# Two weighted sums of a recurrence formed by TensorE instead of VectorE

## The chip, the cores and the metric

The kernel runs on one Trainium2 chip, on all 8 of its cores (two dies of four). Each core works on four images of a batch of 32, 192 channels by 64 x 64 positions, as two pairs. The metric is the device time of the slowest core in microseconds (us). The kernel before takes 2687.63 us, the median of 3 runs (2686.43 to 2689.42).

In what follows TensorE is PE in the rows, VectorE is DVE, ScalarE is ACT, GpSimd is POOL and SyncE is SP.

## The reference

Four layers follow each other: a convolution with batch statistics, a Fourier mixing layer, a recurrence layer, and a Fourier layer again. The change is in the third, a recurrence over the 4096 positions in both directions. Its step, which the kernel computes with two scans and one of maxima:

```python
def step(carry, kv_t):
    p, q, o = carry
    kt, vt = kv_t
    no = jnp.maximum(o, u + kt)
    A = jnp.exp(o - no)
    Bw = jnp.exp(u + kt - no)
    y = (A * p + Bw * vt) / (A * q + Bw)
    no2 = jnp.maximum(w + o, kt)
    A2 = jnp.exp(w + o - no2)
    B2 = jnp.exp(kt - no2)
    return ((A2 * p + B2 * vt, A2 * q + B2, no2), y)
```

Keys, values and a sigmoid gate are products of the group-normalised input with 192 x 192 matrices; the outputs of the two directions are added, multiplied by the gate, normalised over the channels, multiplied by one more matrix and added to the input. All is fp32.

## The kernel before

The recurrence layer (`wkv_layer`) puts the 2 x 192 channels of a pair of images on three tiles of 128 partitions (`TILES`), and cuts the 4096 positions into 8 blocks of 512 (`STEPS`, `T`). A *unit* u is one tile, one step and one direction: 48 units (`UNITS`) for each pair, 16 for each tile. Even units run forwards, odd ones backwards, so that the first 8 units of a tile visit each block for the first time (*first visits*) and the last 8 visit each again (`second(u)`).

VectorE's loop, in the order of its code, does for each unit: the carries, the scan of maxima of the next unit (`top_scan`, L1705), the values (`own_value`, L1726), the gap of the next unit (`top_gap`, L1711), the scan of the lower sums (`past_scan(i, u, 0)`, L1733), `divide(u - 2)` (L1749), the scan of the upper sums, on second visits `join(u - 2)` (L1756), then `fractions(u)`: one instruction over both sums, `past * exp(bonus) + own`, 1024 columns, into `ratio` (L1739). On second visits `gating(u - 2)` (L1764) multiplies by the gate. ScalarE turns the gap into weights (`exps`, L1468 to L1473), copies keys and values out of the product banks (`copy`, L1460), takes the reciprocal of the lower sums as Ln and Exp (`invert`, L1478 and L1480, one unit behind), evaluates the gates (`gates`, L1488, with a table load ahead and one behind), and issues the stores of finished chunks of h (`store_h`, L1495). TensorE forms keys and values two units ahead, and the gates (`product`, L1590 to L1594); a product for an outer tile is two matmuls, one for the middle tile is one 128-wide and two 64-wide ones.

Every engine runs its instructions in the order of its code and waits at semaphores; each loop over units is written out, so nothing is reordered. Of the eight banks of PSUM four (`BANKS`) hold products, two statistics (`stat_ps`) and two results (`out_ps`). Chunks of h lie in 10 slots (`SLOTS`), each reused when its store has landed.

The *final* work of a pair, in frames of five units for each of 8 blocks (`FRAME`, `final`), normalises over channels and applies the last matrix: two statistics (L1626, L1628), their square and variance (L1516, L1521, L1788, L1791), deviations (L1502, L1509, L1524), three results (`result` on TensorE, `final_result` on VectorE, L1773 to L1779). For the first pair it runs beside the recurrence of the second; for the second pair its first steps lie in units 44 to 47 (`EARLY`), and the rest stands alone at the end of the layer, called the tail here. SyncE issues the other transfers in order: the x of the next pair once products are made (`load_x`, L1366), then h and x again for each block and the store of results, and, after all products of the second pair are made, half of the next layer's input (L1421) ahead of the second pair's h (`load_h`, L1375).

## Time and profile before

| | |
|---|---|
| median of 3 runs | 2687.63 us |
| profiled execution | 2695.63 us, span of its slowest core (core 0) 2693.8 us |
| spans of the other cores | 2668.4 to 2687.1 us |
| granted TensorE clock, mean over a core | 0.859 to 0.868 |
| busy in the span of core 0 | PE 1993.1 us (74%), DVE 2107.2 us (78%), ACT 1626.9 us (60%) |

The page below is of core 0. In its second part the span is cut into 40 equal slices, each digit a busy share in tenths.

```profile
span 2693.8 us, 62835 instructions; the slowest of 8 cores (2668.4 to 2693.8 us)
...
PE   3899999999999999558584646444676563875765
PEld 2899999999999855357272211121211121255553
DVE  5888989999999347564844999998999999665554
ACT  4988999999999422144340666555657565525432
...
PEclk9889999999999989788686867776888786988777
DMA  8766666666666512530445000121121214760135
```

The recurrence layer lies between about 1460 and 2371 us, slices 22 to 35. A PEclk of 9 means that the clock was granted at nine tenths of full speed on the mean over the slice. In the timelines a row has its start, its length (summed where a row stands for several), the engine, the line, the operation with its tiles, the shape and a count; what stands in square brackets is idle time of the engine before it and what ended it. One fp32 matmul appears as two records (x2) whose modelled ends overlap, so the distance between starts tells its cost.

### The profile page before, as it was taken

The page shows a single profiled execution, that of the slowest core. Times are in us where ns is not written, and L with a number is a line of the kernel's source. Part 1 is how long each engine was busy: PE and PEld are TensorE (multiplying, and loading weights), DVE is VectorE, ACT ScalarE, POOL GpSimd, SP SyncE. Part 2 cuts the span into 40 slices and gives each one's busy share as a digit, 9 for nine tenths or more (in the row PEclk, how much of TensorE's full clock was granted, in tenths as well). Part 3 has the DMA queues.
Part 4 walks back from the last instruction along what each step waited for, and adds up shares of the span by engine and source line. Part 5 has one row for each costly group of instructions (what it writes and reads, how often), then busy time and mean ns, then how long its engine had stood idle before and what let it go on. Part 6 is the DMA issues. An engine that isn't in the chain of part 4 may idle for free. (4 is left out here: it accounts for less than half of the span.)

```text
span 2693.8 us, 62835 instructions; the slowest of 8 cores (2668.4 to 2693.8 us)
## 1 busy us (share of the span) xinstructions
PE 1993.1 (74%) x26252; PEld 1429.2 (53%) x26252; DVE 2107.2 (78%) x4484; ACT 1626.9 (60%) x2493; POOL 401.4 (15%) x915
## 2 busy tenths in 40 slices
PE   3899999999999999558584646444676563875765
PEld 2899999999999855357272211121211121255553
DVE  5888989999999347564844999998999999665554
ACT  4988999999999422144340666555657565525432
POOL 2443444444444100010000000000000000000000
PEclk9889999999999989788686867776888786988777
DMA  8766666666666512530445000121121214760135
GB/s 271 235 218 224 235 235 237 237 238 237 235 237 235 183 63 94 163 101 1 152 165 177 0 22 13 59 77 52 35 71 66 75 50 147 250 190 1 59 129 164
DMA packets 117163, 379.84 MB, mean 141 GB/s; under 512 B 10256, under 2 KB 23184, under 8 KB 114064
## 3 DMA queue, kind: packets, MB, share of 16 engines
q1 hardware_dynamic: 109968, 363.24, 40.2%
q10 hardware_dynamic: 6912, 12.59, 1.2%
q8 instruction: 207, 3.39, 0.5%
q14 instruction: 76, 0.62, 0.1%
HBM read 312.44 MB, written 63.36 MB: 140 GB/s over the span
## 5 line engine op out<-in xcount | busy, mean ns | idle before, releaser
L273 ACT ACTIVATE stat_patches<-stat_patches,stat_shift,stat_rstd 128x384 f32<-128x384 f32 x1024 | 635.3, 692 | 88.0 <-POOL stat_shift L259 87.7
L412 DVE BATCH_NORM_STATS2 stat_raw<-stat_patches 64x6 f32<-64x384 f32 x1024 | 489.6, 535 | 24.5 <-DMA stat_patches<-patches 24.4
L302 PE MATMUL stat_conv_ps<-stat_patches,held 128*64 128x64 f32 x12288 | 420.8, 226 | 7.8 <-ACT stat_patches L273 4.0
L302 PEld LDWEIGHTS stat_conv_ps<-stat_patches,held 128*64 128x64 f32 x12288 | 391.0, 141 | 13.3 <-ACT stat_patches L273 5.0
L319 PE MATMUL stat_gram_ps<-stat_y 128*128 128x129 f32 x2048 | 301.5, 291 | 0.0
L319 PEld LDWEIGHTS stat_gram_ps<-stat_y 128*128 128x128 f32 x2048 | 252.0, 193 | 17.7
L1468 ACT ACTIVATE wkv_own<-wkv_gap,wkv_col 128x512 f32<-128x512 f32 x96 | 69.2, 721 | 264.5 <-DVE wkv_gap L1711 259.0
L279 ACT ACTIVATE stat_y<-stat_conv_ps 128x384 f32<-128x384 f32 x256 | 218.3, 853 | 12.4 <-PE stat_conv_ps L302 11.8
L446 DVE COPY stat_y<-stat_conv_ps 128x384 f32<-128x384 f32 x256 | 211.1, 825 | 7.4 <-PE stat_conv_ps L302 7.4
L257 POOL TENSOR_TENSOR stat_rstd<-stat_var,stat_half 128x8 f32<-128x8 f32 x128 | 213.2, 1665 | 10.7
L1733 DVE TENSOR_TENSOR_SCAN wkv_past<-wkv_own,wkv_past,wkv_gap 128x512 f32<-128x512 f32 x168 | 214.6, 1278 | 0.0
L324 PE MATMUL stat_gram_ps<-stat_y 128*64 128x65 f32 x2048 | 175.9, 230 | 0.0
L323 PE MATMUL stat_gram_ps<-stat_y 128*64 128x64 f32 x2048 | 175.8, 230 | 0.0
L1008 PE MATMUL f_vec_ps<-f_planes,f_conv 64*64 64x256 f32 x768 | 88.6, 577 | 95.7 <-DVE f_again L1197 60.9
L323 PEld LDWEIGHTS stat_gram_ps<-stat_y 128*64 128x64 f32 x2048 | 140.3, 139 | 31.6
L1590 PE MATMUL wkv_job_ps<-held,wkv_wk 128*128 128x512 f32 x96 | 64.2, 756 | 105.3 <-ACT wkv_kvg L1488 49.4
L324 PEld LDWEIGHTS stat_gram_ps<-stat_y 128*64 128x64 f32 x2048 | 140.2, 139 | 0.0
L1590 PE MATMUL wkv_job_ps<-held,wkv_wr 128*128 128x512 f32 x96 | 64.8, 763 | 98.0 <-ACT wkv_kvg L1488 76.9
L1705 DVE TENSOR_TENSOR_SCAN wkv_top<-wkv_col,wkv_top,wkv_kvg 128x512 f32<-128x512 f32 x96 | 123.3, 1285 | 5.4 <-ACT wkv_kvg L1460 5.1
L1739 DVE SCALAR_TENSOR_TENSOR wkv_ratio<-wkv_past,wkv_col,wkv_own 128x1024 f32<-128x1024 f32 x96 | 123.0, 1281 | 1.8
L74 POOL TENSOR_TENSOR f_gn_rstd<-f_gn_var,f_gn_half 128x3 f32<-128x3 f32 x4 | 3.4, 850 | 782.4 <-DVE f_gn_sq L87 782.4
L1590 PE MATMUL wkv_job_ps<-held,wkv_wv 128*128 128x512 f32 x96 | 66.1, 777 | 71.1 <-ACT wkv_kvg L1460 71.1
(269 smaller groups left out, 4063.8 us busy)
## 6 DMA issues: line engine op xcount, KB each, us to landing
stat_patches<-patches SPq DMA_DIRECT2D x256, 768.0 KB, 4.6
f_again<-after SPq DMA_DIRECT2D x24, 768.0 KB, 5.7
held<-after SPq DMA_DIRECT2D x20, 768.0 KB, 8.6
after<-wkv_h ACTq DMA_DIRECT2D x48, 256.0 KB, 2.0
wkv_h_again<-after SPq DMA_DIRECT2D x16, 768.0 KB, 5.9
after<-f_again SPq DMA_DIRECT2D x12, 768.0 KB, 5.6
out<-f_again SPq DMA_DIRECT2D x12, 768.0 KB, 6.5
held<-L_toeplitz SPq DMA_DIRECT2D x1, 6144.0 KB, 24.6
```

The lines of the kernel that those rows point to most:

```text
L257: pool.tensor_tensor(rstd[:, d % 2, :], var[:, :], half[:, :], ALU.pow).then_inc(scale_steps, 1)
L273: ins = act.activation(at, at, ACT.Relu, bias=shift[:, n // 2 % 2, k:k + 1], scale=rstd[:, n // 2 % 2, k:k + 1])
L279: act.activation(to, of, ACT.Copy).then_inc(read_act, 1)
L302: ins = pe.matmul(conv_ps[64 * image:64 * image + 64, b % BANKS, PATCHES * c:PATCHES * (c + 1)], toeplitz[:, CHUNK * (s % CHUNKS) + GROUP ...
L319: ins = pe.matmul(bank[:, 0:2 * B3 + 1], here[:, n, 0:2 * B3], here[:, n, B3:CH + 1], start=(n == 0), stop=(n == PATCHES - 1), skip_group_ ...
L323: pe.matmul(bank[0:64, CORNER:CORNER + B3], a, a, start=False, stop=(n == PATCHES - 1), skip_group_check=True)
L324: ins = pe.matmul(bank[64:128, CORNER:CORNER + B3 + 1], c, here[:, n, 2 * B3:CH + 1], start=False, stop=(n == PATCHES - 1), skip_group_che ...
L412: ins = dve.bn_stats(raw[:, s % 2, image * JOBS + g, :], patches[0:64, s % BUFFERS, image, GROUP * g:GROUP * (g + 1), :].rearrange("p c n ...
L446: dve.tensor_copy(to, of).then_inc(read_dve, 1)
L1590: pe.matmul(bank, w[:, BLOCK[t, t], :], of(t), start=True, stop=False)
L1705: dve.tensor_tensor_scan(flip(d, top[:, d, BODY[d]]), col[:, MINUS_DECAY, t:t + 1].to_broadcast([P, T]), flip(d, k[:, c * T:(c + 1) * T]), ...
L1733: dve.tensor_tensor_scan(flip(d, past[:, d, which, :]), flip(d, own[:, u % 3, which, SHIFTED[d]]), flip(d, gap[:, u % 2, :]), past[:, d, w ...
```

## The change

The two weighted sums are formed in two new banks of TensorE (`frac_ps`). For the lower sums of every unit, and for the upper sums of second visits, TensorE adds two fp32 matmuls of 128 x 512: one of a diagonal matrix holding exp(bonus) with `past`, one of the identity with `own`. ScalarE's Ln reads the lower sums from the bank, and `divide` of a second visit reads the upper sums from the other. VectorE's `fractions` remains for the upper sums of first visits, 512 columns. `invert`, `divide`, `join`, `gating` and `store_h` come one unit earlier relative to the scans than they did. The products have three banks instead of four, statistics and results share three (`final_bank`), the gates are formed and read in three groups for each tile instead of two, and h has 9 slots instead of 10. The identity is loaded at the start, and VectorE makes three diagonals of it.

```diff
-    BANKS = 4
-
-    SLOTS = STEPS + 2
+    BANKS = 3
+    GATE_PRODUCTS = {6: (0, 1), 7: (2,), 8: (3,), 9: (4, 5), 10: (6,), 11: (7,)}
+    GATE_READS = {8: (0, 1, 2), 10: (3, 4, 5), 12: (6, 7)}
+
+    SLOTS = STEPS + 1
...
-        stat_ps = ps("stat_ps", [P, 2, 512])
-        out_ps = ps("out_ps", [P, 2, 512])
+        frac_ps = ps("frac_ps", [P, 2, 512])
+        final_ps = ps("final_ps", [P, 3, 512])
+        small_ps = final_ps[:, 0, 0:2 * TILES]
...
+        def final_bank(i, b, n):
+            return final_ps[:, (5 * (i * STEPS + b) + n) % 3, :]
...
+            sp.dma_start(ident[:, :], par["ident"]).then_inc(par_in, 16)
...
             def invert(i, u):
                 below = ratio[:, u % 3, 0, :]
-                act.wait_ge(fraction, i * UNITS + u + 1)
-                act.activation(below, below, ACT.Ln).then_inc(inverse, 1)
+                act.wait_ge(frac_made, fractions_made(i, u, 0))
+                if u >= 3:
+                    act.wait_ge(folded, i * folds(UNITS) + folds(u - 3) + 1)
+                act.activation(below, frac_ps[:, 0, :], ACT.Ln).then_inc(inverse, 1)
...
                 for v in range(-1, UNITS + 2):
-                    if v == UNITS - 1 and i + 1 < pairs:
-                        normalise(i + 1)
...
-                    if 1 <= v <= UNITS:
-                        invert(i, v - 1)
+                    if 0 <= v < UNITS:
+                        invert(i, v)
+                        t, r = divmod(v, 2 * STEPS)
+                        if r in GATE_READS:
+                            gates(i, t, GATE_READS[r])
+                    if v == UNITS - 1 and i + 1 < pairs:
+                        normalise(i + 1)
...
-                    if v >= 3 and second(v - 3):
-                        store_h(i, v - 3)
-                store_h(i, UNITS - 1)
+                    if v >= 2 and second(v - 2):
+                        store_h(i, v - 2)
...
             def result(i, b, t):
-                m = b * TILES + t
-
-                pe.wait_ge(out_ready, i * BLOCKS + max(m - 1, 0))
-                channels(out_ps[:, m % 2, :], wo, t, lambda s: h_again[:, b % 2, s, :]).then_inc(out_made, 1)
+                if t == 0:
+                    pe.wait_ge(out_ready, i * BLOCKS + b * TILES)
+                elif t == 1:
+                    pe.wait_ge(squared, i * 2 * STEPS + 2 * b + 2)
+                else:
+                    pe.wait_ge(var_ready, i * 2 * STEPS + 2 * b + 1)
+                channels(final_bank(i, b, 2 + t), wo, t, lambda s: h_again[:, b % 2, s, :]).then_inc(out_made, 1)
 
             def statistic(i, b, which):
                 if which == 0:
                     pe.wait_ge(h_again_in[b % 2], (i * STEPS // 2 + b // 2 + 1) * 16)
-                    pe.wait_ge(var_ready, i * 2 * STEPS + 2 * b)
...
+                if i * STEPS + b:
+                    pe.wait_ge(out_ready, i * BLOCKS + (b - 1) * TILES + which + 1)
...
+            def fractions(i, u):
+                t, s, d, c = unit(u)
...
+                for which in range(2 if second(u) else 1):
+                    pe.wait_ge(sums, i * 4 * UNITS + 4 * u + 3 + which)
+                    if which == 0:
+                        if i or u:
+                            pe.wait_ge(inverse, i * 2 * UNITS + 2 * u - 1)
...
+                    pe.matmul(frac_ps[:, which, :], past_diag[:, t, :], past[:, d, which, :], start=True, stop=False)
+                    pe.matmul(frac_ps[:, which, :], ident[:, :], own[:, u % 3, which, BODY[d]], start=False, stop=True)\
+                        .then_inc(frac_made, 1)
...
                     t, r = divmod(v, 2 * STEPS)
-                    for n in {6: (0, 1), 7: (2, 3), 9: (4, 5), 10: (6, 7)}.get(r, ()):
-                        product(i, gate_job(t, n), wr, t, GATES[n])
+                    if v == AHEAD and i + 1 < pairs:
+                        gn.mix_stats(pe, i + 1, small_ps)
                     if before is not None and v < FINAL_UNITS:
                         final(before, v)
                     if i == pairs - 1 and v >= EARLY:
                         final(i, v - EARLY)
+                    fractions(i, v)
+                    for n in GATE_PRODUCTS.get(r, ()):
+                        product(i, gate_job(t, n), wr, t, GATES[n])
...
             def fractions(i, u):
...
-                dve.scalar_tensor_tensor(out=ratio[:, u % 3, :, :], in0=past[:, d, :, :], scalar=col[:, PAST, t:t + 1],
-                                         in1=own[:, u % 3, :, BODY[d]], op0=ALU.mult, op1=ALU.add).then_inc(fraction, 1)
+                dve.scalar_tensor_tensor(out=ratio[:, u % 3, 1, :], in0=past[:, d, 1, :], scalar=col[:, PAST, t:t + 1],
+                                         in1=own[:, u % 3, 1, BODY[d]], op0=ALU.mult, op1=ALU.add).then_inc(fraction, 1)
 
             def divide(i, u):
...
+                if second(u):
+                    dve.wait_ge(inverse, i * 2 * UNITS + 2 * u + 2)
+                    dve.wait_ge(frac_made, fractions_made(i, u, 1))
+                    dve.tensor_tensor(over, frac_ps[:, 1, :], ratio[:, u % 3, 0, :], ALU.mult).then_inc(folded, 1)
+                    return
...
+                    for t in range(TILES):
+                        ins = dve.tensor_scalar(past_diag[:, t, :], ident[:, :], col[:, PAST, t:t + 1], None, ALU.mult)
+                    ins.then_inc(diagonals, 1)
...
                     past_scan(i, u, 0)
-                    if u >= 2:
-                        divide(i, u - 2)
+                    if u >= 1:
+                        divide(i, u - 1)
                     past_scan(i, u, 1)
-                    if u >= 2:
-                        join(i, u - 2)
-                    fractions(i, u)
-                    if u >= 2:
-                        gating(i, u - 2)
+                    if u >= 1:
+                        join(i, u - 1)
+                    if not second(u):
+                        fractions(i, u)
+                    if u >= 1:
+                        gating(i, u - 1)
...
-                    divide(before, UNITS - 2)
                     divide(before, UNITS - 1)
```

What stands in a row on VectorE, second visits of the first tile, one whole unit. In the kernel before:

```order
L1697 COPY wkv_top<-wkv_top 128x1
L1719 COPY wkv_own<-wkv_own 128x2
L1705 SCALAR_TENSOR_TENSOR wkv_top<-wkv_col,wkv_top,wkv_kvg 128x512
L1726 TENSOR_TENSOR wkv_own<-wkv_own,wkv_kvg 128x512
L1711 TENSOR_TENSOR wkv_gap<-wkv_top,wkv_kvg 128x512
L1733 SCALAR_TENSOR_TENSOR wkv_past<-wkv_own,wkv_past,wkv_gap 128x512
L1749 TENSOR_TENSOR wkv_ratio<-wkv_ratio 128x512
L1733 SCALAR_TENSOR_TENSOR wkv_past<-wkv_own,wkv_past,wkv_gap 128x512
L1756 TENSOR_TENSOR wkv_h<-wkv_h,wkv_ratio 128x512
L1739 SCALAR_TENSOR_TENSOR wkv_ratio<-wkv_past,wkv_col,wkv_own 128x1024
L1764 TENSOR_TENSOR wkv_h<-wkv_h,wkv_kvg 128x512
```

The same unit in the changed kernel:

```order
L1743 COPY wkv_top<-wkv_top 128x1
L1767 COPY wkv_own<-wkv_own 128x2
L1751 SCALAR_TENSOR_TENSOR wkv_top<-wkv_col,wkv_top,wkv_kvg 128x512
L1774 TENSOR_TENSOR wkv_own<-wkv_own,wkv_kvg 128x512
L1757 TENSOR_TENSOR wkv_gap<-wkv_top,wkv_kvg 128x512
L1783 SCALAR_TENSOR_TENSOR wkv_past<-wkv_own,wkv_past,wkv_gap 128x512
L1799 TENSOR_TENSOR wkv_ratio<-wkv_frac_ps,wkv_ratio 128x512
L1783 SCALAR_TENSOR_TENSOR wkv_past<-wkv_own,wkv_past,wkv_gap 128x512
L1810 TENSOR_TENSOR wkv_h<-wkv_h,wkv_ratio 128x512
L1818 TENSOR_TENSOR wkv_h<-wkv_h,wkv_kvg 128x512
```

The instruction over 1024 columns is gone, and the division (L1799) reads a bank and belongs to the unit before, no longer to the one before that.

TensorE in units 43 to 46 of the second pair, in the changed kernel (`wkv_wr` is the last gate product, `wkv_final_ps<-wkv_h_again` the first statistic of the second pair's first block):

```order
L1612 MATMUL wkv_job_ps<-held,wkv_wr 128x512
L1614 MATMUL wkv_job_ps<-held,wkv_wr 128x512
L1685 MATMUL wkv_frac_ps<-wkv_past,wkv_past_diag 128x512
L1686 MATMUL wkv_frac_ps<-wkv_own,wkv_ident 128x512
L1685 MATMUL wkv_frac_ps<-wkv_past,wkv_past_diag 128x512
L1686 MATMUL wkv_frac_ps<-wkv_own,wkv_ident 128x512
L1654 MATMUL wkv_final_ps<-wkv_h_again,wkv_ones 128x512
L1656 MATMUL wkv_final_ps<-wkv_h_again,wkv_ones 64x512 x2
L1685 MATMUL wkv_frac_ps<-wkv_past,wkv_past_diag 128x512
L1686 MATMUL wkv_frac_ps<-wkv_own,wkv_ident 128x512
```

Before, only the gate products and the final work stood there, the last gate product in unit 42; now the sums of unit 45 stand behind the statistic, and the last gate product behind the sums of unit 43.

## Rows read from the trace of the kernel before

**Rows 1.** Windows of core 0: stretch, length, busy us (instructions), PEclk, DMA share, GB/s.

```profile
1640.00:1800.00 160.00, 84.36 (x156) 28.51 (x154) 158.70 (x215) 101.50 (x171) 0.00 (x0) 0.75 0.07 26
1866.00:2226.00 360.00, 239.08 (x521) 75.72 (x521) 356.50 (x490) 236.88 (x390) 0.00 (x0) 0.84 0.17 56
```

**Rows 2.** Groups of VectorE in the recurrence layer: count | busy us, mean ns | idle.

```profile
L1739 DVE SCALAR_TENSOR_TENSOR wkv_ratio<-wkv_past,wkv_col,wkv_own 128x1024 f32<-128x1024 f32 x76 | 97.4, 1281 | 1.4
...
L1775 DVE SCALAR_TENSOR_TENSOR wkv_x_again<-wkv_out_ps,wkv_col,wkv_x_again 128x512 f32<-128x512 f32 x24 | 18.0, 751 | 0.8
...
L1788 DVE SCALAR_TENSOR_TENSOR wkv_spread<-wkv_spread,wkv_stat_ps 128x512 f32<-128x512 f32 x16 | 10.9, 682 | 13.5 <-ACT wkv_spread L1521 13.5
```

**Rows 3.** Timeline of VectorE, a first visit: start us, us, engine, line.

```profile
1651.55 0.14 DVE L1697 COPY wkv_top<-wkv_top 128x1 f32<-128x1 f32 x1
...
1654.12 1.28 DVE L1733 TENSOR_TENSOR_SCAN wkv_past<-wkv_own,wkv_past,wkv_gap 128x512 f32<-128x512 f32 x1
...
1657.21 1.28 DVE L1739 SCALAR_TENSOR_TENSOR wkv_ratio<-wkv_past,wkv_col,wkv_own 128x1024 f32<-128x1024 f32 x1
...
1658.41 0.14 DVE L1697 COPY wkv_top<-wkv_top 128x1 f32<-128x1 f32 x1
```

**Rows 4.** Timeline of VectorE, a second visit.

```profile
1687.40 0.15 DVE L1697 COPY wkv_top<-wkv_top 128x1 f32<-128x1 f32 x1
...
1695.32 0.14 DVE L1697 COPY wkv_top<-wkv_top 128x1 f32<-128x1 f32 x1
```

**Rows 5.** Timeline of TensorE: three 128-wide matmuls, two middle-tile products.

```profile
1792.58 1.91 PE L1592 MATMUL wkv_job_ps<-held,wkv_wr 128*128 128x512 f32 x2
...
1795.52 1.02 PE L1592 MATMUL wkv_job_ps<-held,wkv_wr 128*128 128x512 f32 x2
...
1796.38 1.02 PE L1590 MATMUL wkv_job_ps<-held,wkv_wr 128*128 128x512 f32 x2
...
1677.98 1.12 PE L1590 MATMUL wkv_job_ps<-held,wkv_wr 128*128 128x512 f32 x2
...
1680.04 1.12 PE L1590 MATMUL wkv_job_ps<-held,wkv_wr 128*128 128x512 f32 x2
```

**Rows 6.** Timeline of ScalarE in one first visit.

```profile
1647.38 0.72 ACT L1468 ACTIVATE wkv_own<-wkv_gap,wkv_col 128x512 f32<-128x512 f32 x1 [2.34 <-DVE wkv_gap L1711]
...
1651.27 0.63 ACT L1480 ACTIVATE wkv_ratio<-wkv_ratio 128x512 f32<-128x512 f32 x1
```

**Rows 7.** Windows of core 0: granted clock where TensorE is busy, in two layers.

```profile
1880.00:1890.00 10.00, 9.20 (x22) 3.45 (x22) 9.96 (x14) 7.87 (x14) 0.00 (x0) 1.00 0.01 2
...
200.00:210.00 10.00, 10.00 (x188) 9.30 (x190) 8.31 (x29) 8.14 (x13) 4.23 (x9) 0.81 0.61 198
```

**Rows 8.** Timeline between the two pairs of images.

```profile
1846.64 2.59 DVE L1797 TENSOR_SCALAR held<-held,wkv_gn_rstd,wkv_gn_shift 128x512 f32<-128x512 f32 x2
...
1856.14 0.69 DVE L1749 TENSOR_TENSOR wkv_ratio<-wkv_ratio 128x512 f32<-128x512 f32 x1 [6.90 <-ACT wkv_ratio L1480]
...
1866.19 1.28 DVE L1705 TENSOR_TENSOR_SCAN wkv_top<-wkv_col,wkv_top,wkv_kvg 128x512 f32<-128x512 f32 x1 [1.50 <-ACT wkv_kvg L1460]
```

**Rows 9.** Timelines of SyncE's queue and TensorE, end of the second pair.

```profile
2236.03 0.36 SPq L1386 DMA_DIRECT2D after<-wkv_x_again  x1
...
2240.03 0.36 SPq L1421 DMA_DIRECT2D held<-after  x1
...
2255.67 2.08 PE L1626 MATMUL wkv_stat_ps<-wkv_h_again,wkv_ones 128*128 128x512 f32 x2 [28.17 <-DMA wkv_h_again<-after]
```

**Rows 10.** DMA issues from 2238 to 2253: count, KB each, us to landing.

```profile
held<-after SPq DMA_DIRECT2D x1, 3072.0 KB, 12.1
```

**Rows 11.** Timeline of TensorE in the last blocks.

```profile
2340.30 1.13 PE L1590 MATMUL wkv_out_ps<-wkv_h_again,wkv_wo 128*128 128x512 f32 x2 [1.58 <-DVE wkv_kvg L1775]
...
2351.58 1.13 PE L1590 MATMUL wkv_out_ps<-wkv_h_again,wkv_wo 128*128 128x512 f32 x2 [1.58 <-DVE wkv_kvg L1775]
```

**Rows 12.** Window of the last blocks, columns as in rows 1.

```profile
2310.00:2320.00 10.00, 8.42 (x24) 2.81 (x22) 5.91 (x10) 5.85 (x8) 0.00 (x0) 1.00 0.99 324
```

78 lines of the change are left out of this document (45 added, 33 removed).

## The prediction

> **What bounds the kernel now.** I read the page first for where the changed layer lies, then the windows, the groups by line, one unit of each kind in the timeline, and the places where engines wait. The windows [rows 1] show that in the recurrence layer VectorE is the bound: it is busy 158.70 of 160 us and 356.50 of 360 us, TensorE 84 and 239 us, ScalarE 102 and 237 us. What VectorE sheds there comes off the time as long as the others keep up. A first visit takes 1658.41 - 1651.55 = 6.86 us on VectorE [rows 3], a second visit 1695.32 - 1687.40 = 7.92 us [rows 4]. Outside this layer nothing is touched.
>
> **1. The instruction over both sums.** It is recorded with 1281 ns [rows 2], and the next starts 1658.41 - 1657.21 = 1.20 us after it [rows 3]. Second visits (24 in each pair, 48 in all) lose it whole: 48 x 1.20 = 57.6 us. First visits keep 512 columns of it. The nearest rows of this form over 512 columns take 682 and 751 ns [rows 2], so they save 0.60 or 0.53; I take 0.60, since nothing in a bank is read here: 48 x 0.60 = 28.8 (25.4 at the other end). Sum -86.4. The division of second visits now reads a bank. The old one shows 0.69 [rows 8], the two forms with a bank operand 0.68 and 0.75 [rows 2]: 0 to +3 for 48, I take +1.5. New unit lengths: 6.26 and 6.72 us.
>
> **2. Do the sums arrive in time?** The chain is lower scan, two matmuls, Ln, Exp, division in the next unit; it was two units long. In a first visit the lower scan ends 1654.12 + 1.2 - 1651.55 = 3.8 us into the unit [rows 3]. At the full clock two 128-wide matmuls start 1796.38 - 1795.52 = 0.86 apart [rows 5], so the sum costs 1.72 and is there at about 5.6. ScalarE begins the weights of the next unit 2.7 us into a unit (1647.38 against a unit start of 1644.69) and ends its reciprocal 4.5 us later [rows 6], at 7.2. The division stands at 6.26 + 3.8 = 10.1: 2.9 us to spare. In a second visit the upper sum follows at about 7.3 and is wanted at 10.5. So no wait without final work. In the second pair TensorE's queue is in order and the final work stands ahead of the sums: in the frame position with result and statistic 3.8 us more, covered once by this slack and by the longer unit (VectorE's own final work).
>
> **3. Does TensorE keep up?** For one pair at the full clock: 48 outer products at 1.72 and 24 middle ones at 1680.04 - 1677.98 = 2.06 [rows 5] are 132 us, the 72 new sums (24 + 2 x 24) at 1.72 are 124, together 256; VectorE now needs 24 x 6.26 + 24 x 6.72 = 312. The final work is 8 x 9.70 (11.28 less 1.58 idle [rows 11]) = 78, which makes 334 in the second pair. VectorE's second pair ran from 1846.64 [rows 8] to about 2236.03 [rows 9] plus five units of 7.9, 429 us; less 43 and less the idle time of point 4 it is 376. So TensorE is 82% and 89% loaded, if its clock is at the upper level. Where it was busy 9.20 of 10 us the clock was 1.00 [rows 7]; the 0.75 and 0.84 of the layer [rows 1] come with a TensorE that idles for half of the time. More work should raise it, so it mends itself. For short lags (a matmul at 1.2 GHz is recorded with 1.91 instead of 1.02 [rows 5]) I take +5, between 0 and +15.
>
> At this place a page speaks against the change. The granted clock was 0.81 at 200 to 210 us, in the dense first layer [rows 7], and 1.00 elsewhere. The Trainium skill, page "TensorE: Matmul & The Clock Gate", section "Seeing it yourself", says that dense matmuls on three or more cores of a die can have a current limiter hold that die at 13/16 of full speed. By that rule, which the 0.81 agrees with only for a part of that layer, TensorE would be the bound; it is in the first rival.
>
> **4. Between the pairs.** After 1846.64 VectorE waits 6.90 us for reciprocals that stand behind ScalarE's normalisation, and 1.50 us for a key copy [rows 8], with two short waits 8.9 in all. Now the last reciprocal stands ahead of the normalisation, only one unit is left to divide, and TensorE comes there busy, so the first keys take 1.7 instead of about 3.7. ScalarE's normalisation of the rest still delays the second unit's keys: about 1.4 of idle stays. -7.5 (bounds -9 and -3).
>
> **5. The tail.** Blocks follow each other in 2351.58 - 2340.30 = 11.28 us, with TensorE waiting 1.58 for a result to be read [rows 11]. With three shared banks the third result waits only for the variance; the statistic takes over the wait for that read, but with a result's time in between. TensorE's 9.70 bound the block: 7 x 1.58 = -11. But each of the first blocks moves four transfers of 768 KB, 3.1 MB; in 9.70 us that is 324 GB/s, just what the DMA gave at 0.99 share [rows 12]. I give back 3 of a possible 11: -8. The first block also starts with a busy TensorE instead of a slow one, two products at 1.9 less: -3 (0 to -4).
>
> **6. The h of the second pair comes late.** SyncE issues the 3072 KB load for the next layer once the last results are stored (2236.03 to 2240.03 [rows 9]) and all products are made; only behind it goes the first h, and the first statistic started at 2255.67 after 28.17 us of waiting [rows 9], which cost nothing. Let E be the end of unit 42 (2236). The last gate product now stands behind the sums of unit 43: 3.8 + two sums of 1.72 + 1.72 = E + 9 at the full clock, E + 12 at the lower level, instead of E + 4. The load lands 12.1 later [rows 10], h about 3.5 after it (2255.67 - 2252.1), at E + 24 to E + 28. Behind the waiting statistic are the sums of unit 45, behind them Ln, Exp, and ScalarE's weights of unit 47. The division of unit 45 is due at E + 3 x 6.72 + 3.8 = E + 24; it needs the statistic at the low clock (3.9), a sum (1.7 to 3.4) and 1.3 for Ln and Exp. Stall 6 to 13 us: +10.5, as unit 46 and 47 each still pass TensorE and ScalarE one after the other.
>
> **7. The rest.** One DMA issue (0.36 [rows 9]) and three short VectorE instructions at the start, less than the 2.59 for 4096 columns [rows 8]: +1 (0 to 2). With 9 slots of h the second unit of a tile needs the store of the tile's last chunk, issued one unit before: +1 (0 to 4). ScalarE's two more table loads for each tile lie in its free 40% [rows 1], nothing.
>
> Sum: -86.4 + 1.5 + 5 - 7.5 - 8 - 3 + 10.5 + 1 + 1 = -85.9. The profiled execution took 2695.63 (span 2693.8) and would take 2609.7; it stands 8.0 above the median of 2687.63, so the median becomes 2601.7, say 2602.
>
> **Rivals.**
> A. TensorE becomes the bound. If the clock stays at the 0.75 and 0.84 of rows 1, it needs 256 / 0.75 + 334 / 0.84 = 739 us for the two pairs, VectorE 312 + 376 = 688: +51 and without my +5, so about 2648; at 0.81 throughout 728, about 2637. For it: pauses remain in units 12 and 13 of a tile. Against it: the clock of 1.00 at 92% busy.
> B. The shorter chain doesn't close beside the final work: the division waits 1 us in each of 43 units, +43 - 5: 2640. For it: in-order TensorE carries 3.8 us of final work in one unit and middle-tile products of 2.06. Against it: 2.9 us to spare, and the lag is worked off in the next unit.
> C. Slower than before: TensorE's clock stays under the point where 590 us of its work at full speed fills the 785 us that the two pairs take now, 0.75. At 0.70 it is 843: +58 over now, less the gains of points 4 and 5: about 2730. For it: the mean of 0.75 in a stretch of the first pair, and now every unit waits for TensorE. Against it: that mean is of an engine half idle.
> D. h isn't late, since the load is quicker or the reciprocals of unit 45 have room: no +10.5, about 2591.
>
> **How the numbers follow.** Forecast 0.62 (its own range 2590 to 2618), A 0.11, B 0.12, C 0.04, D 0.11. The range of 2586 to 2642 holds the forecast, most of B and D and the mild half of A. 0.2% of the time, 5 us, is about what a measurement of this kernel tells from no change. Only C is slower, and a mild form of it could be no change: faster 0.94, same 0.02, slower 0.04.
>
> **What would show it.** Right: the group over 1024 columns gone, 48 instructions over 512 columns left; units of 6.3 and 6.7 us in the first pair with VectorE at 99%; a granted clock near 1.0 in the second pair; the wait of VectorE between the pairs under 2 us; a wait of TensorE for h of 6 us or more in unit 45 and VectorE idle behind it; tail blocks of 9.7 to 10.7 us. Wrong: VectorE waiting for Exp or for the sums in every unit (B), TensorE busy all the time with a clock under 0.85 (A, C), or a division in unit 45 without a wait (D). If VectorE's idle in the two pairs exceeds 25 us outside unit 45, point 2 or 3 was wrong.

## The result and the profile after

The changed kernel took 2620.6 us, the kernel before beside it 2687.0 us: a ratio of 0.9753, 95% interval 0.9733 to 0.9772, so 66.4 us less. The forecast was 2602 us, range 2586 to 2642. Direction and mechanism held; the gain was 19 us smaller than summed, and the time lies 3 us outside the forecast's own narrower range of 2590 to 2618. The median of 2620.6 counts one execution in which the cores of one half of the chip ran at a lower clock than the others; all numbers from here on leave such executions out, and the changed kernel's median is then 2620.0.

The page of the changed kernel, its head and three rows of its second part (the slowest core is now core 1):

```profile
span 2618.2 us, 64475 instructions; the slowest of 8 cores (2597.6 to 2618.2 us)
...
PE 2169.2 (83%) x26828; PEld 1505.3 (57%) x26828; DVE 2027.6 (77%) x4439; ACT 1641.1 (63%) x2505; POOL 399.8 (15%) x915
...
PE   2899999999999999585675779888898977785765
DVE  5899999999999546565665699999999996665554
PEclk9999999999999989897778799999999998987777
```

TensorE is busy for 176 us more than on the page of before, VectorE for 80 us less, and in slices 24 to 33, which lie in the recurrence, the clock's digit is 9, where it was 6 to 8. The windows of core 1 (columns as in [rows 1]) say the same:

```profile
1480.00:1640.00 160.00, 137.93 (x323) 48.89 (x322) 157.65 (x229) 113.40 (x191) 0.00 (x0) 0.96 0.04 14
1640.00:1800.00 160.00, 131.91 (x305) 52.26 (x304) 156.35 (x234) 114.72 (x183) 0.85 (x1) 0.98 0.22 78
1800.00:2160.00 360.00, 322.90 (x791) 117.41 (x792) 347.72 (x510) 259.60 (x418) 0.00 (x0) 1.00 0.17 61
```

In the two pairs TensorE is busy 84% and 90% of the time (forecast 82 and 89) at a clock of 0.96 to 1.00 (0.75 and 0.84 in [rows 1]); VectorE is still the engine that is nearly always busy. The groups of VectorE in the layer by line and shape (count | busy us, mean ns | idle before them and what ended it), which answer to [rows 2] (the group over 1024 columns is counted there from 1640 us on only, in the whole layer it had 96 instructions):

```profile
L1789 DVE SCALAR_TENSOR_TENSOR wkv_ratio<-wkv_past,wkv_col,wkv_own 128x512 f32<-128x512 f32 x48 | 36.1, 752 | 1.6
...
L1799 DVE TENSOR_TENSOR wkv_ratio<-wkv_frac_ps,wkv_ratio 128x512 f32<-128x512 f32 x48 | 32.1, 668 | 10.1 <-PE wkv_frac_ps L1686 10.1
L1803 DVE TENSOR_TENSOR wkv_h<-wkv_ratio 128x512 f32<-128x512 f32 x48 | 32.0, 668 | 5.2 <-DMA after<-wkv_h 5.2
```

The group over 1024 columns is gone. What is left of it, 48 instructions over 512 columns, takes 752 ns, not 682. The division of second visits reads a bank in 668 ns (L1799), as long as the division of first visits takes without one (L1803), so the bank costs nothing. L1803 writes its result into a slot of h and so has to wait until the slot's last store has landed (the expectations below call it "the end product of a second visit"; in the code it belongs to first visits). Two new waits stand at the ends of the rows: 10.1 us for the sums in the bank, 9.4 of it in the last units, and 5.2 us for stores of h (L1803), 4.8 to 8.2 us over the eight cores.

**Where the time went, by stage.** The spans between these points were read on all eight cores; the table has the median core: A from the layer's first scan of maxima (L1751, before L1705) to the second pair's first, B from there to the last such scan, C from there to the first result of the last pass (L1828, before L1773), D from there to its last statistics.

| kernel | A | B | C | D | time, us |
|---|---|---|---|---|---|
| before | 371.1 | 402.6 | 18.9 | 89.4 | 2687.0 |
| changed | 328.8 | 373.1 | 26.8 | 85.9 | 2620.0 |
| changed, once more | 328.8 | 373.6 | 27.5 | 82.3 | 2618.4 |

A and B differ by under 5 us between the cores, C by up to 5.0, D by up to 6.7, while the point at which a core reaches the layer differs by up to 28 us (1458.9 to 1487.0 before). That is why the table tells what a single time of the slowest core can't. It also goes with the profiled execution of before being 8 us long: its slowest core 0 came to the layer at 1487.0, the median core at 1467.2, and was no slower in A and B. From A to D the sums are -42.3, -29.5, +7.9 and -3.5 (-7.1 in the second profile). The forecast by the same points was -77.9 - 7.5 = -85.4 for A and B together (points 1, 3, 7 and 4), +7.5 for C (points 5 and 6), -8 for D. So C is as forecast, and 13.6 us are missing in the two pairs, 1 to 4.5 us in the last pass.

**A second visit.** Timeline of VectorE in the changed kernel (start us, us), where two joins (L1810) and the gatings (L1818) behind them stand:

```profile
1552.75 0.66 DVE L1810 TENSOR_TENSOR wkv_h<-wkv_h,wkv_ratio 128x512 f32<-128x512 f32 x1
1553.45 0.69 DVE L1818 TENSOR_TENSOR wkv_h<-wkv_h,wkv_kvg 128x512 f32<-128x512 f32 x1
1554.06 0.15 DVE L1743 COPY wkv_top<-wkv_top 128x1 f32<-128x1 f32 x1
...
1559.73 0.67 DVE L1810 TENSOR_TENSOR wkv_h<-wkv_h,wkv_ratio 128x512 f32<-128x512 f32 x1
1560.43 0.69 DVE L1818 TENSOR_TENSOR wkv_h<-wkv_h,wkv_kvg 128x512 f32<-128x512 f32 x1
```

The gating starts 0.70 us after the join whose output it reads. Before, the sums' instruction stood between the two:

```profile
1578.18 0.67 DVE L1756 TENSOR_TENSOR wkv_h<-wkv_h,wkv_ratio 128x512 f32<-128x512 f32 x1
1578.76 1.28 DVE L1739 SCALAR_TENSOR_TENSOR wkv_ratio<-wkv_past,wkv_col,wkv_own 128x1024 f32<-128x1024 f32 x1
1579.96 0.68 DVE L1764 TENSOR_TENSOR wkv_h<-wkv_h,wkv_kvg 128x512 f32<-128x512 f32 x1
```

The join then cost 0.58. So a second visit shed the 1.20 us of [rows 3] and pays 0.12 more for its join: 6.85 us against 7.92 [rows 4], a saving of 1.07. A first visit takes 6.33 us instead of 6.86, a saving of 0.53, since the short sum fills 0.67 us of the old 1.20:

```profile
1501.95 0.75 DVE L1789 SCALAR_TENSOR_TENSOR wkv_ratio<-wkv_past,wkv_col,wkv_own 128x512 f32<-128x512 f32 x1
1502.62 0.15 DVE L1743 COPY wkv_top<-wkv_top 128x1 f32<-128x1 f32 x1
```

**The new stall.** Timelines of SyncE's queue, TensorE and VectorE of the changed kernel at the end of the second pair, which answer to [rows 9]:

```profile
2150.82 0.36 SPq L1407 DMA_DIRECT2D after<-wkv_x_again  x1
2160.83 0.36 SPq L1442 DMA_DIRECT2D held<-after  x1
2161.30 0.43 SPq L1396 DMA_DIRECT2D wkv_h_again<-after  x1
...
2176.21 2.07 PE L1654 MATMUL wkv_final_ps<-wkv_h_again,wkv_ones 128*128 128x512 f32 x2 [10.28 <-DMA wkv_h_again<-after]
...
2183.52 0.69 DVE L1799 TENSOR_TENSOR wkv_ratio<-wkv_frac_ps,wkv_ratio 128x512 f32<-128x512 f32 x1 [7.71 <-PE wkv_frac_ps L1686]
```

SyncE issues the 3 MB early load 10 us after the result's store (the prediction: E + 9, E being that store), h right behind it; h is there 14.9 us later, and TensorE, which holds the sums of unit 45 behind the statistic, has stood still for 10.28 us. VectorE idles 7.71 us for that sum, then 1.72 for the next one.

### The profile page after: what moved, and what is told of

It reads as the page before. It is cut to its first block and busy times, and to the rows that moved or that the text cites. A ratio compares the mean times of both kernels' runs of the same rounds, so it can differ in the third digit from the quotient of the medians.

```text
span 2618.2 us, 64475 instructions; the slowest of 8 cores (2597.6 to 2618.2 us)
## 1 busy us (share of the span) xinstructions
PE 2169.2 (83%) x26828; PEld 1505.3 (57%) x26828; DVE 2027.6 (77%) x4439; ACT 1641.1 (63%) x2505; POOL 399.8 (15%) x915
## 5 line engine op out<-in xcount | busy, mean ns | idle before, releaser
L302 PE MATMUL stat_conv_ps<-stat_patches,held 128*64 128x64 f32 x12288 | 414.9, 225 | 7.1 <-ACT stat_patches L273 4.9
L302 PEld LDWEIGHTS stat_conv_ps<-stat_patches,held 128*64 128x64 f32 x12288 | 385.6, 139 | 12.2 <-ACT stat_patches L273 5.8
L257 POOL TENSOR_TENSOR stat_rstd<-stat_var,stat_half 128x8 f32<-128x8 f32 x128 | 212.9, 1663 | 10.7
L1685 PE MATMUL wkv_frac_ps<-wkv_past,wkv_past_diag 128*128 128x512 f32 x288 | 160.5, 640 | 62.3 <-DVE wkv_past L1783 62.2
L1686 PE MATMUL wkv_frac_ps<-wkv_own,wkv_ident 128*128 128x512 f32 x288 | 151.9, 610 | 0.0
L1685 PEld LDWEIGHTS wkv_frac_ps<-wkv_past,wkv_past_diag 128*128 128x128 f32 x288 | 48.1, 193 | 161.4 <-DVE wkv_past L1783 124.8
L1751 DVE TENSOR_TENSOR_SCAN wkv_top<-wkv_col,wkv_top,wkv_kvg 128x512 f32<-128x512 f32 x96 | 123.3, 1285 | 6.8 <-ACT wkv_kvg L1481 6.5
L1503 ACT ACTIVATE wkv_ratio<-wkv_frac_ps 128x512 f32<-128x512 f32 x96 | 57.0, 594 | 106.1 <-PE wkv_frac_ps L1686 106.0
```

Source lines behind the costliest of these rows:

```text
L257: pool.tensor_tensor(rstd[:, d % 2, :], var[:, :], half[:, :], ALU.pow).then_inc(scale_steps, 1)
L302: ins = pe.matmul(conv_ps[64 * image:64 * image + 64, b % BANKS, PATCHES * c:PATCHES * (c + 1)], toeplitz[:, CHUNK * (s % CHUNKS) + GROUP ...
L1685: pe.matmul(frac_ps[:, which, :], past_diag[:, t, :], past[:, d, which, :], start=True, stop=False)
L1686: pe.matmul(frac_ps[:, which, :], ident[:, :], own[:, u % 3, which, BODY[d]], start=False, stop=True)\
```

## The experiments

Stages in us of the median core, and the time with its ratio to the kernel before:

| kernel | A | B | C | D | time | ratio (95%) |
|---|---|---|---|---|---|---|
| e1, store earlier | 326.9 | 369.9 | 26.4 | 83.9 | 2615.6 | 0.9746 (0.9725 to 0.9766) |
| e2, h first | 328.9 | 373.5 | 16.1 | 83.0 | 2605.8 | 0.9709 (0.9685 to 0.9732) |
| e3, one matmul | 324.8 | 366.2 | 22.4 | 81.9 | 2602.5 | 0.9691 (0.9667 to 0.9715) |
| e4, no part loads | 329.1 | 372.6 | 26.1 | 82.0 | 2616.8 | 0.9750 (0.9730 to 0.9771) |
| e6, store later | 339.5 | 382.5 | 25.6 | 85.2 | 2634.3 | 0.9816 (0.9799 to 0.9832) |
| e7, three matmuls | 347.9 | 403.9 | 33.8 | 83.4 | 2676.1 | 0.9966 (0.9953 to 0.9978) |
| e8, gating behind | 327.6 | 371.5 | 26.8 | 83.2 | 2612.9 | (two executions) |
| e9, h ahead of store | 329.0 | 372.8 | 25.7 | 75.8 | 2611.9 | 0.9728 (0.9710 to 0.9746) |
| e10, extra sum | 347.4 | 388.8 | 25.9 | 83.3 | 2652.7 | 0.9876 (0.9859 to 0.9892) |
| b3: e2, e8, e9 | 328.0 | 371.9 | 16.5 | 76.5 | 2598.1 | 0.9672 (0.9653 to 0.9691) |
| b4: e1, e2, e9 | 327.6 | 369.9 | 16.1 | 78.9 | 2597.1 | 0.9671 (0.9656 to 0.9686) |

Two profiles of the same changed kernel differ by 0.8 us in C and by 3.6 us in D, by 0.5 us or less in A and B. Less than that says nothing. The runs were made in several rounds; the kernel before took 2685.2 to 2687.0 us in them, so the times of two rounds compare to about 2 us.

**e3: does TensorE set the pace?**

```diff
-                    pe.matmul(frac_ps[:, which, :], past_diag[:, t, :], past[:, d, which, :], start=True, stop=False)
-                    pe.matmul(frac_ps[:, which, :], ident[:, :], own[:, u % 3, which, BODY[d]], start=False, stop=True)\
+                    pe.matmul(frac_ps[:, which, :], ident[:, :], own[:, u % 3, which, BODY[d]], start=True, stop=True)\
                         .then_inc(frac_made, 1)
```

> Edit to the changed kernel: each weighted sum is one matmul instead of two; the term of the past is left out of both sums, so the values differ, and the work of the other engines is the same. It takes 288 matmuls of about 0.64 us from TensorE, 184 us in all. Theory that VectorE's chain sets the pace through both pairs (my prediction with its terms corrected): nothing but the lag at the edges goes, 0 to 5 us, so 2615 to 2621 us. Rival (TensorE bounds the units, or is late for each divide, so that part of the missing 19 us is its): 15 us or more go, 2606 us or less.

The 288 matmuls of this expectation are records: 144 matmuls leave, 72 in each pair, and at the 0.86 us between starts [rows 5] that is 62 us a pair at the full clock, 124 in all and not 184.

Measured: 2602.5 us, 18 less, which by the time alone would be the rival's. The stages say otherwise. VectorE's units are as long with half of the sums' matmuls gone: 6.33 and 6.85 us, 8.44 and 8.96 with final work. A and B lose 10.9 us, of which 5.2 are the wait for stores of h that is gone here too: the division of first visits (L1802 in this run) has no idle time left.

```profile
L1802 DVE TENSOR_TENSOR wkv_h<-wkv_ratio 128x512 f32<-128x512 f32 x48 | 32.0, 667 | 0.0
```

That leaves about 5.7 us for TensorE's lag in a few units, 4.4 us for it in C, and 0.4 to 4 in D. TensorE doesn't bound the units; its lag costs what point 3 allowed for (+5). The expectation had counted neither the stores nor the end of the layer, so its number (2615 to 2621) missed while its theory of the units held. Why the stores are in time with fewer matmuls, this run doesn't tell.

**e7: how near is it?** The opposite edit.

```diff
-                    pe.matmul(frac_ps[:, which, :], past_diag[:, t, :], past[:, d, which, :], start=True, stop=False)
+                    for _ in range(2):
+                        pe.matmul(frac_ps[:, which, :], past_diag[:, t, :], past[:, d, which, :], start=True, stop=(_ == 0))
```

> Edit to the changed kernel: the first matmul of each weighted sum is done twice, so that a sum takes three matmuls instead of two; the output is the same. 288 more matmuls of about 0.62 us are 178 us. TensorE was busy 82 and 89 of 100 in the two pairs of 329 and 373 us, which leaves it 59 and 41 us; the added work is 89 us in each. If TensorE's load is what decides once VectorE's units are shorter than its, the pairs grow by 30 and 48 us and the time comes to about 2700 us (2680 to 2720). Rival: TensorE's busy time holds waits that the modelled ends hide, so that it takes the work in more cheaply, 2650 us or less.

Measured: 2676.1 us, between the theory's low end and the rival, so neither number held. A and B grew by 19.1 and 30.8 us. The work added is not the 89 us of the expectation, which took a record's 0.62 us for its cost though records overlap. The timeline of TensorE, core 4, has the two matmuls of the past 1.72 us ahead of the identity's:

```profile
1540.66 1.88 PE L1686 MATMUL wkv_frac_ps<-wkv_past,wkv_past_diag 128*128 128x512 f32 x4
1542.38 1.02 PE L1687 MATMUL wkv_frac_ps<-wkv_own,wkv_ident 128*128 128x512 f32 x2
```

So a matmul costs 0.86, and 72 of them add 62 us to each pair. Windows of core 4 and its groups of VectorE:

```profile
1640.00:1800.00 160.00, 151.38 (x361) 63.03 (x360) 148.26 (x222) 108.44 (x174) 0.85 (x1) 0.99 0.12 42
1830.00:2190.00 360.00, 346.64 (x856) 130.65 (x855) 321.21 (x469) 236.51 (x385) 0.00 (x0) 1.00 0.16 56
```

```profile
L1804 DVE TENSOR_TENSOR wkv_h<-wkv_ratio 128x512 f32<-128x512 f32 x48 | 32.3, 673 | 13.4 <-ACT wkv_ratio L1505 7.1 <-DMA after<-wkv_h 6.2
...
L1800 DVE TENSOR_TENSOR wkv_ratio<-wkv_frac_ps,wkv_ratio 128x512 f32<-128x512 f32 x45 | 30.7, 682 | 29.1 <-PE wkv_frac_ps L1687 28.3 <-issue 0.2
```

TensorE is busy 95 to 96% and VectorE waits for the sums, mostly in second visits: in the first pair most first visits stay at 6.33 us and second visits, 6.85 us in the changed kernel, take 6.8 to 10.4. Of the 62 us added to each pair 43 and 31 were taken in without making it longer. The changed kernel's TensorE is idle for 51 us of A and 45 of B (core 1), so with a TensorE busy all the time they would have grown by 11 and 17 us, which makes about 2650 us. Measured are 19 and 31, with 19 and 20 us of idle time left on core 4, and 7 more in C: the room is smaller than the idle time. What keeps TensorE from filling it, this run doesn't tell.

**e1 and e6: the nine slots of h.** In e1 ScalarE issues the store at the start of its unit, in e6 one unit later:

```diff
                     finals = before is not None and 0 <= v < FINAL_UNITS
+                    if v >= 2 and second(v - 2):
+                        store_h(i, v - 2)
...
-                    if v >= 2 and second(v - 2):
-                        store_h(i, v - 2)
```

```diff
-                    if v >= 2 and second(v - 2):
-                        store_h(i, v - 2)
+                    if v >= 3 and second(v - 3):
+                        store_h(i, v - 3)
+                store_h(i, UNITS - 1)
```

> Edit to the changed kernel: ScalarE issues the store of a finished h at the start of a unit's work instead of at its end; the same stores, the same two units behind. My theory: in the changed kernel VectorE's unit is shorter than the nine slots of the ring of h allow for, and the end product of a second visit then waits for a store to land, 0.54 us and 4.62 us on the slowest core; an earlier issue takes both waits out, so the time falls by 4 to 7 us, to about 2615 us, and the end product of a second visit waits for no DMA in the layer. Rival: these waits only stand in place of time that TensorE would need anyway; then VectorE waits for a sum in the bank instead, and the time stays within 2 us of the changed kernel's 2620.6 us.

> Edit to the changed kernel: each finished h is stored one unit later, as the kernel before does it, while the ring keeps the nine slots of the changed kernel. Theory that the ring of nine slots needs the earlier store: at four places of the two pairs a slot's store lands 6 to 8 us after it is wanted, the end product of a second visit waits for a DMA there, and the time comes to 2640 to 2650 us. Rival: the ring has slack and the 4.62 us seen once is a chance meeting of transfers; then the time stays under 2628 us.

Measured: e1 -1.9 and -3.2 us in A and B, 2615.6 us as expected, and on no core a wait for a store before the division of first visits; e6 +10.7 and +9.4 us with waits at four places. That division's group in e1 (core 2) and in e6 (core 1):

```profile
L1803 DVE TENSOR_TENSOR wkv_h<-wkv_ratio 128x512 f32<-128x512 f32 x48 | 32.0, 668 | 0.3 <-ACT wkv_ratio L1505 0.3
```

```profile
L1804 DVE TENSOR_TENSOR wkv_h<-wkv_ratio 128x512 f32<-128x512 f32 x48 | 32.1, 670 | 24.6 <-DMA after<-wkv_h 24.6
```

The mechanism is shown: 0, 5.2 and 24.6 us of waiting for stores as they are issued earlier, as changed, and later (the 0.3 of e1 is for ScalarE). e6 came 6 us below its expected time, its waits being 4.9 to 7.6 us. In the changed kernel one wait in the second pair is most of it (another, in the first pair, is 0.4 to 0.5 us on four cores and 1.8 to 2.6 on the other four), and the queues show where it comes from (timelines of SyncE's queue, ScalarE's queue and VectorE):

```profile
1945.36 0.36 SPq L1407 DMA_DIRECT2D after<-wkv_x_again  x1
1945.88 0.36 SPq L1396 DMA_DIRECT2D wkv_h_again<-after  x1
...
1947.69 0.33 ACTq L1520 DMA_DIRECT2D after<-wkv_h  x1
...
1954.43 0.69 DVE L1803 TENSOR_TENSOR wkv_h<-wkv_ratio 128x512 f32<-128x512 f32 x1 [4.62 <-DMA after<-wkv_h]
```

The 256 KB store is issued 2 us behind two transfers of 768 KB and lands after 6.6 us, where seven stores in the 64 us before landed after 2.1 us in the median (one of them after 7.9, where nothing waited for it).

**e2: the order of SyncE's loads at the end.**

```diff
+                    if b == 0:
+                        sp.wait_ge(job_made, pairs * TILES * JOBS)
+                        early = slice(0, TOKENS // 2)
+                        sp.dma_start(xn[:, :, early], out_rows[0, :, :, early]).then_inc(handed_on, 16)
```

(the same three lines leave their place ahead of the last pair's loads).

> Edit to the changed kernel: SyncE issues the loads of the first h and the first x of the last pair's second pass ahead of the 3 MB early load of the next input, instead of behind it. My theory: the stall in unit 45 (VectorE idle 7.71 us for a sum of TensorE, which stood 10.28 us for that h) is the h's transfer lying behind the early load and in its traffic; with the h first the stall goes, 7 to 11 us of it, and the time comes to about 2611 us; up to half of that may be given back in the last pass, whose loads then meet the early load. Rival: the h is late because the product that it needs of VectorE is late, or because its buffer comes free late; then the stall stays above 5 us and the time stays at 2618 to 2621 us.

Measured: C 16.1 us on all eight cores instead of 25.0 to 30.0, 10.7 less in the median, and 2605.8 us, 5 below what was expected. Nothing was given back in D. TensorE in e2, core 4, at the place of the 10.28 us:

```profile
2160.88 1.02 PE L1687 MATMUL wkv_frac_ps<-wkv_own,wkv_ident 128*128 128x512 f32 x2
2161.74 1.02 PE L1655 MATMUL wkv_final_ps<-wkv_h_again,wkv_ones 128*128 128x512 f32 x2
```

The statistic follows the sum without a wait, at the upper clock level (1.02 us a pair of records instead of 2.07). The stall of point 6 was the order of two loads, and C is now 2.8 us shorter than before the change.

**e4 and e9: the last pass.** e4 leaves out the four 768 KB part loads; e9 swaps two lines:

```diff
-                    if b < STEPS // 2:
-
-                        part = slice((STEPS // 2 + b) * T, (STEPS // 2 + b + 1) * T)
-                        sp.dma_start(xn[:, :, part], out_rows[0, :, :, part]).then_inc(handed_on, 16)
```

```diff
                 for b in range(STEPS):
+                    if b + 2 < STEPS:
+                        load_h(i, b + 2)
                     store_result(i, b)
                     if b + 2 < STEPS:
-                        load_h(i, b + 2)
                         load_x_again(i, b + 2)
```

> Edit to the changed kernel: the four 768 KB loads of the second half of the next layer's input, which are issued in the first four blocks of the last pass, are left out (so that the later part is computed from other data). My theory: blocks of 14.6 and 16.5 us in the last pass, between blocks of 9.67 us, are waits for h behind these loads on full DMA engines; without them the blocks come to about 10 us, and the time falls by 6 to 10 us, to about 2612 us. Rival: the long blocks are the new wait of the last pass's matmuls for banks that are now shared with the sums, which no DMA touches; then the time stays at 2618 to 2621 us with blocks as before.

> Edit to the changed kernel: in the last pass SyncE issues the load of the h of two blocks on ahead of the store of a block's result, instead of behind it; the h waits for the matmuls that read its buffer, which end about 4 us before the result is there. My theory, mended after the run without the four part loads (whose blocks of the last pass still took 10.5 to 11.5 us): the statistics' matmuls wait for an h that was issued too late, its landing taking 8.7 us behind a result's store; issued 4 us earlier it is in time, blocks come near 9.7 us, and the last pass shortens by 5 to 8 us: about 2614 us. Rival: the transfers as a whole fill the DMA engines in the last pass; then the order of issue changes less than 2 us.

In the changed kernel the blocks of core 1 follow each other in 9.68, 14.61, 9.67, 16.54, 9.67, 11.96 and 9.68 us: the forecast's 9.70, and between them blocks in which TensorE waits for h:

```profile
2213.19 1.94 PE L1654 MATMUL wkv_final_ps<-wkv_h_again,wkv_ones 128*128 128x512 f32 x2 [3.07 <-DMA wkv_h_again<-after]
```

e4 took the long blocks down to between 10 and 12 us on four cores, with one of 12.1 to 14.2 left on each of the others, and D came to 82.0, within what two profiles of the changed kernel differ. So the volume of the part loads was at most a part of it, and my theory missed. e9, with all transfers kept, brought 75.8 us, 6.5 to 10.1 less; two of its cores have all seven blocks at 9.67 or 9.68 us, six others keep one to three of 9.8 to 12.2. In e9's queue the load stands 3.8 us ahead of the store it used to follow (timelines of SyncE's queue and TensorE, core 2), and the statistic that needs it, 9.4 us after the issue, waits for nothing:

```profile
2213.38 0.36 SPq L1396 DMA_DIRECT2D wkv_h_again<-after  x1
2217.15 0.36 SPq L1407 DMA_DIRECT2D after<-wkv_kvg  x1
...
2222.80 1.02 PE L1655 MATMUL wkv_final_ps<-wkv_h_again,wkv_ones 128*128 128x512 f32 x2
```

The banks shared anew are not what held the last pass, since e9 leaves them alone.

**e8 and e10: the price of VectorE's instructions.** e8 moves `gating(i, u - 2)` behind the carries of the next unit (ahead of `top_scan`), away from the join; e10 adds a sum to first visits, ahead of the upper sum:

```diff
                     own_carry(i, u)
+                    if u >= 2:
+                        gating(i, u - 2)
...
-                    if u >= 1:
+                    if u == UNITS - 1:
                         gating(i, u - 1)
```

```diff
+                dve.scalar_tensor_tensor(out=gap[:, u % 2, :], in0=past[:, d, 0, :], scalar=col[:, PAST, t:t + 1],
+                                         in1=own[:, u % 3, 0, BODY[d]], op0=ALU.mult, op1=ALU.add)
```

> Edit to the changed kernel: VectorE multiplies a finished h by its gate behind the carries of the following unit instead of right behind the join, so that these two instructions, of which the second reads what the first wrote, no longer stand next to each other. Theory: the changed kernel lost 0.12 to 0.14 us in each second visit because the two now stand adjacent and start 0.70 us apart instead of 0.58; second visits then go from 6.85 to about 6.72 us, and 48 of them make 5 to 6 us, of which the later h may give 2 to 5 us back to the wait for a slot of the ring: 2615 to 2620 us in all. Rival: the spacing of 0.70 is what the instruction itself takes; then units stay at 6.85 us and the time stays at 2620 us or rises.

> Edit to the changed kernel: in each first visit VectorE forms the lower sum once more, ahead of the upper sum, into a tile that nothing reads any more; TensorE still forms the one that is used. It puts back on VectorE the instruction that the change took off first visits, 48 of them. First theory: the instruction's whole price is what first visits saved, 0.53 us (6.86 to 6.33 us): the two pairs grow by 25 us to a total of about 2646 us, and first visits stand at 6.86 us. Rival: it costs its own duration and the 0.2 us beyond 0.53 were lost to what the change put in its place (a divide next to the scans, the last sum next to it): first visits at 7.05 us, the two pairs 34 us longer, about 2655 us.

e8, timeline of VectorE:

```profile
1560.54 0.67 DVE L1810 TENSOR_TENSOR wkv_h<-wkv_h,wkv_ratio 128x512 f32<-128x512 f32 x1
1561.12 0.15 DVE L1743 COPY wkv_top<-wkv_top 128x1 f32<-128x1 f32 x1
1561.19 0.16 DVE L1767 COPY wkv_own<-wkv_own 128x2 f32<-128x2 f32 x1
1561.26 0.69 DVE L1818 TENSOR_TENSOR wkv_h<-wkv_h,wkv_kvg 128x512 f32<-128x512 f32 x1
```

The join costs 0.58 again and second visits go to 6.66 us, 0.19 less (8.96 to 8.77 with final work), a little more than its theory had. The 0.12 of the join is the larger part; 0.05 more is the carries' second copy, behind which the next instruction starts after 0.07 where the scan of maxima started after 0.12. 48 x 0.19 is 9.1 us, but A and B lost only 2.8: VectorE's idle time on core 1 up to the last scan grew from 14.5 to 20.9 us, 1.3 of the growth in waits for stores of h and the rest mostly in waits for ScalarE. ScalarE waits for the finished h before it issues the store, so a later h would hold it up; that is argued and no run tests it. The 0.12 is shown, and moving it away is worth little here. In e10 first visits took 6.99 us, 0.66 more (timeline of VectorE, core 6, the two sums and what follows):

```profile
2119.98 0.75 DVE L1789 SCALAR_TENSOR_TENSOR wkv_gap<-wkv_past,wkv_col,wkv_own 128x512 f32<-128x512 f32 x1
2120.65 0.75 DVE L1791 SCALAR_TENSOR_TENSOR wkv_ratio<-wkv_past,wkv_col,wkv_own 128x512 f32<-128x512 f32 x1
2121.31 0.69 DVE L1830 TENSOR_TENSOR wkv_final_ps<-wkv_final_ps,wkv_spread 128x512 f32<-128x512 f32 x1
```

A and B grew by 34.3 us, of which 48 x 0.66 are 31.7, and the time by 34 (beside the second run of the changed kernel). These are near the rival's numbers (7.05 and 34 us), and the first theory missed: 0.66 to 0.67 is the price of a sum over 512 columns among independent neighbours, and one of 1024 columns, at 1.20, is cheaper than two of 512. First visits could only save 1.20 - 0.67.

**b3 and b4: a better version.** The edits that helped, together, with the changed kernel beside them.

> The changed kernel once more, beside the combined kernels, so that these are compared with it under the same conditions. All theories expect 2618 to 2623 us.

> Three edits to the changed kernel together: the h and x of the last pass's first block are loaded ahead of the 3 MB early load, the h of two blocks on is loaded ahead of a result's store in the last pass, and the gating stands behind the carries of the next unit. By the stages of the single runs (medians over the cores): 10.7 us in the step from the last scan to the last pass, 10.1 us in the last pass, 2.8 us in the two pairs, 23.6 us in all if they add up, so about 2598 us (2594 to 2603). Rival: the edits meet on the same DMA engines and half of one of them is given back; then 2603 to 2609 us.

> Three edits to the changed kernel together: the store of a finished h at the start of ScalarE's unit, the h and x of the last pass's first block ahead of the early load, and the h of two blocks on ahead of a result's store in the last pass. By the stages of the single runs: 5.1 us in the two pairs, 10.7 and 10.1 us at the end, 25.9 us in all, so about 2595 us (2591 to 2601). If it is the better of the two combined kernels, the wait for a slot is worth more than the adjacent pair of dependent instructions; if the other is, the reverse. Rival: the edits meet on the same DMA engines and half of one of them is given back; then 2600 to 2607 us.

Measured: 2598.1 and 2597.1 us, both as expected, 21 us below the changed kernel (2618.4) and 3.3% below the kernel before. Of the 23.6 and 25.9 us that the single edits made together, 20 and 21 came; in b4 the last pass gave 3 us back (78.9 against e9's 75.8). b3 and b4 can't be told apart. b4 is simpler: it changes nothing but where three kinds of transfer are issued.

## Why the prediction came out as it did

| step of the prediction | forecast | measured, from |
|---|---|---|
| 1, sums off VectorE | -86.4 | -76.8: 48 x 1.07 + 48 x 0.53 (timelines) |
| 1, divide reads a bank | +1.5 | 0 (668 ns) |
| 3, TensorE's lag | +5 | about +5.7 in A and B (e3) |
| 4, between the pairs | -7.5 | about -6.4: 8.9 us of idle to 2.5 |
| 7, start and slots of h | +2 | slots 5.1 (e1), start 0 (9.0 us from the first scan of maxima to the first lower scan, before and after) |
| 5 and 6, stage C | +10.5 - 3 = +7.5 | +7.9, by e2 +10.7 and -2.8 |
| 5, last pass | -8 | -3.5 and -7.1 (two profiles) |
| sum | -85.9 | -67.4 and -69.8 by stages (two profiles), -66.4 by the times |

**Point 1** is the step that failed, in size: the term was 9.6 us too large. 3.4 us of it come from the choice of the 682 ns row for the short sum. The row of 751 ns was the right one (e10 gives its price as 0.66). The reason given against it, that nothing in a bank is read, could not tell the two rows apart, since both [rows 2] read one (`wkv_stat_ps` and `wkv_out_ps`). What does differ is the scalar: the row of 751 ns and the sum take it from a column of values (`wkv_col`), the row of 682 ns has the constant -1.0 in the code. That this is the cause no run tests. The other 6.2 us come from taking the removed instruction's 1.20 whole: with it gone, join and gating are neighbours, the second reading what the first writes, and this costs 0.12 (e8). The order of the instructions had this pair in it.

**Point 2** held but for one place: in the first pair, which has no final work beside it, VectorE waits for sums 0.23 us in all on core 1 and at most 1.4 on the others, and once 1.07 us for ScalarE's weights. There are 14.5 us of idle time on core 1 up to the last scan and 9.4 in the two units behind it, under the 25 us that would have meant a wrong step.

**Point 3** held, with a small lag. The granted clock is 0.96 to 1.00 where TensorE is busy 84 to 90% of the time, so more work did raise it; with half of the sums' matmuls gone (e3) it was 0.88 in A and 0.91 in B. The rule weighed there, of the Trainium skill's page "TensorE: Matmul & The Clock Gate", section "Seeing it yourself", would allow a die to be held at 13/16; the trace doesn't show that in this layer, with all eight cores at this load. Rivals A and C fall by the clock, B by e3 (units are as long with one matmul for a sum as with two), and D by the stall in unit 45. e7 shows that the room is real but not large.

**Point 4** held within 1.1 us (waits of 0.61, 1.50 and 0.37 are left where 8.9 us stood in all [rows 8]).

**Point 5**, the last pass, had the right block (9.67 against 9.70) and gave back too little. It blamed volume; e4 and e9 show that the order of issue is the larger part. Before, a block of 11.28 us left time for an h that was requested behind the store; with 9.7 it doesn't.

**Point 6** held in place and size: SyncE's load at E + 10, h at E + 25, a stall of 7.7 and 1.7 us against 6 to 13. e2 shows its cause and its size: 10.7 us against 10.5.

**Point 7** is the second mis-sized term: the slots of h cost 5.1 us, not 1, and outside its bounds of 0 to 4. It named the place, the second unit of a tile, but gave no time for the store to land; the one that mattered was issued behind 1.5 MB of SyncE's and took 6.6.

The misses nearly all have one sign, so they add up instead of cancelling. That the time lies in the range of 2586 to 2642 is owed to a range kept wide for rivals that did not occur; the forecast's own, 2590 to 2618, it misses.

The terms of the two pairs close to within 1 us: -76.8, -6.4, +5.7 and +5.1 make -72.4, A and B together are -71.8. Between the profiled executions the change is 75.7 us rather than 66.4, because that of before lay 8 us above its median. The forecast was right to take this off.

## What to carry to other kernels

Price a removed instruction by what its neighbours do once they meet, not by its own slot: look in the new order for a pair in which the second reads the first's output. When a bound engine gets faster, list every transfer that was issued "just in time" behind something else on its queue (a store behind a store, a load behind a result or an early prefetch) and move the issue ahead before trusting that it stays hidden: here three moved kinds of issue were worth 21 us, a third of what the change itself gave. And compare stages over all cores rather than the slowest core's time when the parts in front scatter more than the effect.

## What the runs showed of the hardware

- Two VectorE instructions over 512 columns of which the second reads the first's output start 0.70 us apart, with an independent one between them the first costs 0.58 (second visits of the changed kernel and e8).
- A scalar_tensor_tensor over 512 columns costs 0.66 us among independent neighbours (e10), over 1024 columns 1.20.
- A division that takes one operand from a PSUM bank took 668 ns, like the one that takes both from SBUF (L1799, L1803).
- A store of 256 KB landed after 2.1 us in the median, and after 6.6 us where it was issued 2 us behind 1.5 MB of another queue.
- TensorE, recorded as busy 84 and 90% of a stage, took 62 us more work in each (72 matmuls of 0.86) at a cost of 19 and 31 us (e7), with the granted clock at 0.99 to 1.00.
